# Product-key memory on one core: four of eight heads by dense weights over the streamed table instead of gathered rows

**Profile.** One profiled execution on the slowest core, in us unless ns is written; L12 is line 12 of the kernel. 1 busy time (PEld: TensorE's weight loads), 2 busy tenths in 40 slices (PEclk: granted clock), 3 DMA queues, 4 the chain that ended last, 5 costly groups with the idle time before them and its releaser, 6 DMA issues. The chain is left out here.

```text
span 6261.9 us, 56986 instructions
## 1 busy us (share of the span) xinstructions
PE 3202.4 (51%) x10896; PEld 2288.9 (37%) x10896; DVE 3460.5 (55%) x12104; ACT 2372.3 (38%) x7025; POOL 4528.0 (72%) x4624
## 2 busy tenths in 40 slices
PE   3113455566663345556664344556665334455557
PEld 1112233444442233344443233344444222334445
DVE  4654555655565556566656555566556555556332
ACT  1323333443443333344443333434444333344332
POOL 1777777777777777777777777777777777777750
PEclk9855555555555555555555555555555555555555
DMA  1212222223222212222321222222222222222220
GB/s 21 52 50 52 52 52 53 52 52 52 52 52 52 51 52 51 53 52 51 52 53 51 53 52 52 51 52 51 52 52 52 51 52 52 52 52 52 53 40 1
DMA packets 192720, 310.27 MB, mean 50 GB/s; under 512 B 117728, under 2 KB 118304, under 8 KB 192352
## 3 DMA queue, kind: packets, MB, share of 16 engines
q0 software_dynamic: 147584, 302.42, 20.4%
q1 hardware_dynamic: 39584, 2.87, 0.4%
q10 hardware_dynamic: 5184, 1.18, 0.1%
HBM read 304.98 MB, written 1.18 MB: 49 GB/s over the span
## 5 line engine op out<-in xcount | busy, mean ns | idle before, releaser
L453 POOL DMA_INDIRECT rows<-kv_table,row_i x4608 | 4521.3, 981 | 1531.3 <-issue 1317.9
L766 ACT ACTIVATE rows<-rows,row_w 128x128 f32<-128x128 f32 x4608 | 1396.3, 389 | 1838.1 <-ACTq L763 1838.0
L1007 DVE TENSOR_REDUCE kv<-rows 128x128 f32<-128x2048 f32 x288 | 1038.9, 3607 | 287.9 <-DVEq L1005 287.7
L503 PE MATMUL heads_ps<-vm,heads_probsT 128*128 128x64 f32 x2304 | 523.4, 407 | 971.1 <-PEq L501 964.2
L503 PEld LDWEIGHTS heads_ps<-vm,heads_probsT 128*128 128x128 f32 x2304 | 484.7, 313 | 1058.5 <-issue 1058.5
L477 PE MATMUL heads_ps<-kT,qmT 64*128 64x512 f32 (+3 forms) x960 | 685.4, 854 | 91.9 <-PEq L570 72.7
L879 DVE TENSOR_REDUCE heads_nmax<-heads_ps 128x1 f32<-128x256 f32 (+8 forms) x288 | 235.5, 818 | 381.4 <-DVEq L878 381.4
L687 ACT ACTIVATE heads_probsT<-heads_ps 128x512 f32<-128x512 f32 (+3 forms) x480 | 217.6, 482 | 550.5 <-ACTq L705 549.8
L477 PEld LDWEIGHTS heads_ps<-kT,qmT 64*128 64x128 f32 x960 | 259.9, 305 | 317.1 <-issue 290.4
L503 PE MATMUL select_ps<-v,select_probsT 128*128 128x64 f32 x1008 | 222.6, 410 | 270.7 <-PEq L497 270.7
L698 ACT ACTIVATE heads_probs<-heads_ps,heads_nmax 128x256 f32<-128x256 f32 (+8 forms) x288 | 227.6, 790 | 245.6 <-ACTq L697 243.7
(11 more groups left out here) (167 smaller groups left out, 5338.2 us busy)
## 6 DMA issues: line engine op xcount, KB each, us to landing
rows<-kv_table,row_i POOLq DMA_INDIRECT x4608
out<-outt ACTq DMA_DIRECT2D x36, 32.0 KB
patch<-x_in SPq DMA_DIRECT2D x64, 16.0 KB
w_s<-w SPq DMA_DIRECT2D x2, 256.0 KB, 4.1
posb<-pos SPq DMA_DIRECT2D x1, 256.0 KB, 3.0
b_s<-b SPq DMA_DIRECT2D x1, 256.0 KB, 4.3
keys_bd<-keysT SPq DMA_DIRECT2D x16, 8.0 KB, 1.7
wpk<-wq_pk SPq DMA_DIRECT2D x1, 128.0 KB, 3.2
```

Source lines behind the costliest of these rows:

```text
L453: pool.indirect_dma_start(out=rows[:, g % RING, r, :], out_offset=None, in_=kv_table, in_offset=bass.IndirectOffsetOnAxis(ap=row_i[:, i, g ...
L503: last = mm(t.M[:, 0:D], t.probsT[:, j * P:(j + 1) * P], v(j), start=(j == 0), stop=(j == n - 1))
L766: last = nc.scalar.activation(row, row, ACT.Copy, scale=row_w[:, i, g, r:r + 1])
L1007: step(V.tensor_reduce(kv[:, :, g, :], slot.rearrange("p r (w d) -> p w d r", w=2), AX.X, ALU.add))
```

**Old kernel.**

| what | value |
|---|---|
| time, median of 3 runs | 6262.58 us (6261.87 to 6263.69) |
| the profiled execution: its own time / its span | 6261.9 us / 6261.9 us |
| TensorE matmul / weight load busy | 3202.4 us (51%) / 2288.9 us (37%) |
| VectorE busy | 3460.5 us (55%) |
| ScalarE busy | 2372.3 us (38%) |
| GpSimd busy | 4528.0 us (72%) |
| DMA, mean share of 16 engines | about 0.2, 50 GB/s |

**Computes.**

```python
# HEADS 8, NUM_KEYS 64, PK_TOPK = FINAL_TOPK = 16, DIM 64; the table has 8*4096 rows
q = (x @ Wq_pk).reshape(b, n, 2, HEADS, 32).transpose(2, 0, 1, 3, 4)
sim = einsum('pbnhd,pkhd->pbnhk', q, pk_keys)            # 2 x 64 scores for a head
scores, idx = top_k(sim, 16)
index = idx[0][..., :, None] + 64 * idx[1][..., None, :]  # 256 pairs
score = scores[0][..., :, None] + scores[1][..., None, :]
final_scores, pk_idx = top_k(score, 16)
final_indices = take_along_axis(index, pk_idx)
w = softmax(final_scores)                                 # 16 weights for a token and a head
k = sum(w * keys_table[final_indices + head * 4096]);  v = sum(w * values_table[...])
```

**Change tried.** Heads 0 to 3 are gathered as before, with two ring buffers. For heads 4 to 7 nothing is gathered. Instead the whole table of these heads (4 x 4096 rows of 512 bytes, 8.4 MB) is streamed through SBUF for every tile of 128 tokens, in 32 chunks of 512 slots with four buffers. For each chunk TensorE builds the score of every slot in PSUM (three bf16 matmuls that spread the two score halves, split into three bf16 parts, and a fourth that adds -1e30 to slots that were not chosen), ScalarE takes the exponential, and TensorE contracts the result, in f32, with the chunk. VectorE finds for each key of either half a rank and a reach, from which a comparison tells which slots are chosen. VectorE's sum of the gathered rows becomes four tensor_tensor additions. PSUM is divided anew: the head attention has three banks instead of five, so two heads are in flight only with up to 4 tiles of past tokens; two banks serve the lookup. Some buffers share space.

```diff
-RING = 4
+DENSE = 4
+SPARSE = HEADS - DENSE
+RING = 2
+KEPT = 3
+STREAM = 4
 EXPERTS, HID = 8, 128
 EPS = 1e-5
 BANK = 512
+DENSE_BLOCKS = SLOTS // P
+CHUNK = BANK // P
+CHUNKS = DENSE_BLOCKS // CHUNK
+HALVES = 2
+MATCHED = (KEYS - 1) * 32
...
+LOOKUP = [1, 1, 1] + DENSE * CHUNKS * [2] + [2, 1]
...
-    return 2 if n * P <= 2 * BANK else 1
+    return 2 if n * P <= BANK else 1
+def wide(n):
+    return n * P > 2 * BANK
...
             chains.append((at(gather, s + 1), 0, GATHER))
+            chains.append((at(lookup, s + 1), 0, LOOKUP))
...
-        x = scratch("heads", 5, 4 * BANK)
+        x = scratch("heads", 3, 2 * BANK)
+        x.tail = x.ps[:, NT * P:3 * BANK]
         y = scratch("select", 3, NT * P)
+        gelT = y.probsT[:, 0:EXPERTS * P].rearrange("p (e t) -> p e t", e=EXPERTS)
+        ysc = y.probs[:, 0:EXPERTS * D].rearrange("p (e d) -> p e d", e=EXPERTS)
+        lifted = ps("lifted_ps", [P, BANK])
+        found = ps("found_ps", [P, BANK])
...
+            def stream_tables(first):
+                for g in range(DENSE):
+                    for c in range(CHUNKS):
+                        r = c % STREAM
+                        if not first or g > 0 or c >= STREAM:
+                            sp.wait_ge(table_free[r], 1)
+                            sp.sem_inc(table_free[r], -1)
+                        sp.dma_start(table[:, r, :], slots[g, c]).then_inc(table_landed[r], 16)
...
-                    for g in range(HEADS):
+                    for g in range(SPARSE):
...
+            def lookup(_b, i):
+                k = i % KEPT
+                pe.wait_ge(above_ready, 1)
+                pe.sem_inc(above_ready, -1)
+                for g in range(DENSE):
+                    last = nc.tensor.transpose(lifted[:, g * P:(g + 1) * P],
+                                               above[:, k, g, :, :].rearrange("p w s -> p (w s)"), ident[:])
+                last.then_inc(above_turned, 1)
+                yield
+                yield
+                yield
+                def gathered(n):
+                    g, c = n // CHUNKS, n % CHUNKS
+                    pe.wait_ge(table_landed[n % STREAM], 16)
+                    pe.sem_inc(table_landed[n % STREAM], -16)
+                    if n == 0:
+                        pe.wait_ge(found_read, 1)
+                        pe.sem_inc(found_read, -1)
+                    for m in range(CHUNK):
+                        last = mm(found[:, g * P:(g + 1) * P], weight[:, n % 2, m * P:(m + 1) * P],
+                                  table[:, n % STREAM, m * P:(m + 1) * P], start=(c + m == 0),
+                                  stop=(c == CHUNKS - 1 and m == CHUNK - 1))
+                    return last
+                for n in range(DENSE * CHUNKS):
+                    g, c = n // CHUNKS, n % CHUNKS
+                    half = n * HALVES // CHUNKS
+                    if n == 0:
+                        pe.wait_ge(parts_ready, 1)
+                        pe.sem_inc(parts_ready, -1)
+                    else:
+                        pe.wait_ge(weight_ready, 1)
+                        pe.sem_inc(weight_ready, -1)
+                        if n * HALVES % CHUNKS == 0:
+                            pe.sem_inc(closed_free, 1)
+                    if n * HALVES % CHUNKS == 0:
+                        pe.wait_ge(closed_ready, 1)
+                        pe.sem_inc(closed_ready, -1)
+                    for m in range(CHUNK):
+                        o = lifted[:, m * P:(m + 1) * P]
+                        s = spread[:, c * CHUNK + m, :, :].rearrange("p e s -> p (e s)")
+                        for w in range(3):
+                            mm(o, s, part[:, w, g * P:(g + 1) * P], start=(w == 0), stop=False)
+                        j = 2 * ((c * CHUNK + m) % (DENSE_BLOCKS // HALVES))
+                        last = mm(o, closed[:, half % 2, j:j + 2, :].rearrange("p e s -> p (e s)"), barred[:],
+                                  start=False, stop=True)
+                    last.then_inc(lifted_ready, 1)
+                    if n > 0:
+                        gathered(n - 1).then_inc(table_free[(n - 1) % STREAM], 1)
+                    yield
+                pe.wait_ge(weight_ready, 1)
+                pe.sem_inc(weight_ready, -1)
+                pe.sem_inc(closed_free, 1)
+                n = DENSE * CHUNKS - 1
+                gathered(n).then_inc(found_ready, 1)
+                yield
+                yield
...
+                def turn():
 
                     pe.wait_ge(x.probs_ready, 1)
                     pe.sem_inc(x.probs_ready, -1)
+                    for j0 in range(0, n, 4):
+                        for j in range(j0, min(j0 + 4, n)):
+                            last = nc.tensor.transpose(x.ps[:, j * P:(j + 1) * P], x.probs[:, j * P:(j + 1) * P], ident[:])
+                        last.then_inc(x.probsT_ready, 1)
+                    pe.wait_ge(x.probsT_copied, -(-n // 4))
+                    pe.sem_inc(x.probsT_copied, -(-(-n // 4)))
+                def outcome(g, where):
+                    for j in range(n):
+                        last = mm(where[:, 0:D], x.probsT[:, j * P:(j + 1) * P], vm[:, j, g * D:(g + 1) * D],
+                                  start=(j == 0), stop=(j == n - 1))
+                    last.then_inc(x.ctx_ready, 1)
+                for g in range(sets):
+                    head_scores(g, range(n))
+                yield
+                yield
+                for g in range(HEADS):
+                    if sets == 2:
+                        context(x, lambda j: vm[:, j, g * D:(g + 1) * D], n, g % sets * BANK, first=(g == 0))
+                        if g + sets < HEADS:
+                            head_scores(g + sets, range(n))
+                    elif wide(n):
+                        turn()
+                        if g + 1 < HEADS:
+                            head_scores(g + 1, range(8))
+                        outcome(g, x.tail)
+                        if g + 1 < HEADS:
                             pe.wait_ge(x.ctx_read, 1)
                             pe.sem_inc(x.ctx_read, -1)
+                            head_scores(g + 1, range(8, n))
+                    else:
+                        turn()
+                        if g + 1 < HEADS:
+                            head_scores(g + 1, range(n))
+                        if g > 0:
+                            pe.wait_ge(x.ctx_read, 1)
+                            pe.sem_inc(x.ctx_read, -1)
+                        outcome(g, x.M)
...
+            def lookup(_b, i):
+                k = i % KEPT
+                act.wait_ge(above_turned, 1)
+                act.sem_inc(above_turned, -1)
+                copy(part[:, 0, :], lifted[:], part_high)
+                yield
+                act.wait_ge(part_left, 1)
+                act.sem_inc(part_left, -1)
+                copy(part[:, 1, :], left, part_mid)
+                yield
+                yield
+                for n in range(DENSE * CHUNKS):
+                    act.wait_ge(lifted_ready, 1)
+                    act.sem_inc(lifted_ready, -1)
+                    nc.scalar.activation(weight[:, n % 2, :], lifted[:], ACT.Exp).then_inc(weight_ready, 1)
+                    yield
+                yield
+                act.wait_ge(found_ready, 1)
+                act.sem_inc(found_ready, -1)
+                for g in range(DENSE):
+                    last = nc.scalar.activation(
+                        kv[:, :, SPARSE + g, :], found[:, g * P:(g + 1) * P].rearrange("p (w d) -> p w d", w=2), ACT.Copy,
+                        scale=w_inv[:, k, SPARSE + g:SPARSE + g + 1])
+                last.then_inc(found_kept, 1)
+                act.sem_inc(table_free[(DENSE * CHUNKS - 1) % STREAM], 1)
+                act.wait_ge(found_kept, 1)
+                act.sem_inc(found_kept, -1)
+                act.sem_inc(kv_ready, 1)
+                act.sem_inc(found_read, 1)
...
+            def by_key(w, fold):
+                both = work[:].rearrange("p (r k) -> p r k", k=DENSE * KEYS)
+                flat = [P, TOPK * DENSE, KEYS // 2, 2]
+                step(V.tensor_tensor(work[:].rearrange("p (r k t) -> p r k t", k=KEYS // 2, t=2),
+                                     code[:, w, :, :, :].rearrange("p r g t -> p (r g) t").unsqueeze(2).broadcast_to(flat),
+                                     names[:, w, :].rearrange("p (k t) -> p k t", t=2).unsqueeze(1).broadcast_to(flat),
+                                     ALU.bitwise_xor))
+                for n in (8, 4, 2):
+                    step(V.tensor_tensor(both[:, 0:n, :], both[:, 0:n, :], both[:, n:2 * n, :], fold))
+                return both[:, 0, :], both[:, 1, :]
...
+                kept = i % KEPT
+                V.tensor_tensor(above[:, kept, :, :, :],
+                                sims[:].rearrange("p (w g) s -> p g w s", w=2)[:, SPARSE:, :, :],
+                                top_v[:, :, 0:1].rearrange("p (w g) s -> p g w s", w=2)[:, SPARSE:, :, :]
```

(174 more changed lines are left out.)

162 lines of the change are left out of this document (88 added, 74 removed).

**Forecast.** GpSimd's gathers were taken to bound the kernel; after halving, TensorE would set a 143 us step (50 lookup, 60 rest, 33 waits). 36 steps, 5150 us, plus ends of about 450 gave 5600 us, range 4950 to 6550.

**Effect.** Change in run time: +6.6%.

The changed kernel took 6676.22 us (median of 4 runs, 6675.27 to 6680.04) against 6262.43 us (median of 4): a ratio of 1.066, 95% interval 1.065 to 1.068. It is slower by 414 us, where a gain was forecast.

A forecast was written before the change was run, and what follows sets the result against it.

The forecast's parts named there:

- GpSimd bounds the kernel before, and its gathers halve: Gathers on GpSimd: 128 of 1.27 us give a 162 us step, 5839 of 6262.6 us; the change halves that to 81.
- another engine will set the step: Step after the change: with GpSimd down to 81 us, TensorE was expected to decide, at 143 us a step.
- The other engines: ScalarE and VectorE: ScalarE level, losing 19 us a step and gaining about 19; VectorE near 95 us against 96.
- TensorE's lookup, 50 us a step: Lookup matmuls on TensorE: 30 + 60 = 90 us at a clock near 0.5, some 50 us with the clock mostly high.
- The rest of TensorE's work, 60 us: TensorE outside the lookup: busy 89 us a step before, forecast at 60 us with the clock mostly high.
- Waits of 33 us: TensorE waiting for VectorE and ScalarE: shallower PSUM split and fixed order add some 33 us a step.
- The ends: Ends of the pipeline outside the 36 steps: 420 us before, forecast at about 450 us after.
- three-bank split: Rival B of the experiments, head attention: three PSUM banks bring most of the loss, 30 us a step or more; no chance given.
- A stuck clock, 7800 us: TensorE's clock stays at 0.5: 179 us work and 25 waits a step, about 7800 us; slower overall had chance 0.25.
- VectorE's selection: Rival C of the experiments, VectorE: selection is the larger part, 6150 us or more without the lookup; no chance given.
- TensorE's work alone sets the step: Theory A of the experiments, TensorE: doubled contractions would add 19 to 29 us a step, giving 7350 to 7700 us.

**Why the prediction was wrong.**

The prediction was 5600 us, and the kernel took 6676: slower by 6.6% where 11% faster was forecast. It went wrong mainly in one term: the lookup's work on TensorE was put at 50 us a step and took 75.5.

**The main cause.** Halving the gathers was worth only 1009 us, and everything that replaces them costs 1422 us, of which the lookup on TensorE is 878. With one part after the other, in this order:

| kernel | us | change |
|---|---|---|
| before | 6262 | |
| half of the gathers (with their scaling, sums and mapping) left out, no replacement | 5254 | -1009 |
| and the head attention in three PSUM banks instead of five | 5627 | +373 |
| and VectorE's new selection, two ring buffers for four, additions for reductions, shared buffers | 5798 | +171 |
| and the lookup, all of it: the change | 6676 | +878 |

The lookup on TensorE is the largest price; without it the change, with the memory half left out, would be 465 us faster than before. Had the lookup come without the other two prices, 6676 - 373 - 171 = 6132 us would be left if prices simply add. No run showed that, and the kernel can't have it: the lookup's two PSUM banks are those that the head attention gave up, and it needs the ranks and reaches of the new selection.

**GpSimd bounds the kernel before, and its gathers halve: right.** A step was 164 us with 128 gathers of 1.27 us. After, 64 gathers take (2463.4 + 690.9) / 2304 = 1.37 us each, 88 us a step, and GpSimd waits for others. But the sentence that "another engine will set the step" is only half of it. With half of the gathers and no replacement the step is still 136.5 us, and no engine is over 63% busy: TensorE works 88 us of it and waits 48, for ScalarE's copies and VectorE's layer norms above all. GpSimd's 162 us had hidden that floor, only 28 us lower.

**The other engines: right.** ScalarE was forecast level and is (2450 against 2372 us), VectorE was put near 95 us a step and is at 3312.6 / 36 = 92.

**TensorE's lookup, 50 us a step: the step that failed; it took 75.5.** First and most, the count. One f32 matmul of the program leaves two records, so the contraction is 256 records a step, and the forecast priced 128. They took 38.6 us a step, and half of that, 19 us, is what the forecast had left out. The row that its price of 0.235 us came from shows it: the first matmul of the experts is made 8 times for each of 36 tiles, 288 times, and the row counts x576. Second, the clock was to be high for most of it; it was 0.80 on average. The clock and the prices of single records share the other 6 of the 25 us. This split is an estimate: it takes half of the records at the clock that all of them had. By terms it comes out alike: the contraction was 30 of the 90 us that the forecast scaled down to 50, so some 17 against 38.6 measured; the bf16 matmuls some 33 against 37. For the scale of the clock: at the full one the records follow one another every 0.112 us (f32) and 0.056 us (bf16), which gives 256 x 0.112 + 512 x 0.056 = 57 us; at the half one every 0.213 and 0.107 us, 109 us; 75.5 lies between.

**The rest of TensorE's work, 60 us: right**, 58. In the changed kernel without its lookup the same work takes 86.3 us a step at a clock of 0.52; with the lookup the clock is 0.80. So of the lookup's 75.5 us the rest of TensorE's work gives back 28.4, and 22.2 go into waits that shrink from 63.6 to 41.4; 24.8 us a step remain.

**Waits of 33 us: too few, 41.4.** The ends were put at 450 us beside 36 steps. Counted in that way they are 563 - 175 = 388, so this term was too high. (From the kernel before to the changed one they grew by 50 us: 21 before the first tile's keys, 28 behind the last tile's, where the three-bank split alone adds 27.) Sum: 36 x 174.7 + 388 = 6677 us, where 36 x 143 + 450 = 5598 was forecast. A step is 31.7 us longer than forecast, 25.5 from the lookup and 8.4 from the waits, less 2.1 from the rest, each rounded; 36 x 31.7 = 1141 us, less 62 from the ends.

**A stuck clock, 7800 us, named as the way to the other side: not what happened.** The clock rose, from 0.54 to 0.80, and the loss came all the same.

**Rivals.** The three-bank split costs 373 us, measured without the lookup, and VectorE's selection with what comes along with it 171: real prices, but together they leave a gain of 465 us. That TensorE's work alone sets the step fell too: with every contraction made twice the kernel took 7161 us, 13.8 us a step for 28.3 us of records, as waits shrank by 11. And with three quarters of the contractions left out it took 6808 us, more than with all of them: the clock fell from 0.80 to 0.70, the rest of TensorE's work and the spread matmuls took 15 us a step longer, and the waits grew by 10, mostly for the exponentials and comparisons of the lookup. A step of this kernel is TensorE's work at the clock that goes with it, plus waits that shrink by some of what is added.

Open is what share of the 48 us of waits in the kernel without replacement comes from the order and what from the low clock of the work that others wait for; no run set the clock by itself. Open too is how the 171 us divide between the selection and what changed with it.

**What to carry to other kernels.**

The busy time of the bounding engine tells what a step costs, not what it would cost without it: before work is moved off a bound, leave that work out and time the kernel, and you have what a replacement that costs nothing would win. Here it was 1009 us, and the count of gathers had suggested 64 x 1.27 us a step, 2900 in all. Then price the replacement against that number, with everything that makes room for it (PSUM banks, selection), and count records of the trace, not matmuls of the program. The number is not a strict bound: here the replacement also raised the clock and gave back 28 us a step of TensorE's other work.

**What the runs showed of the hardware.**

- Leaving out 192 of the lookup's 768 matmul records of a step made the kernel 2% slower (6808 us against 6676): the granted clock went from 0.80 to 0.70, and the waits from 41.4 to 51.8 us a step. The mean time of a remaining contraction record went from 0.151 to 0.258 us. That is more than the 0.213 of the half clock in a train, so it is not the clock alone: a train of eight records has become a pair.
- In every trace here the clock has only the two levels 0.5 and 1.0; the figures between are averages. The Trainium skill, "TensorE: Matmul & The Clock Gate", section "HAM oscillation — how this bites in real kernels", tells of a kernel whose clock fell in the waits between its bursts of matmuls. The traces agree in direction: 0.54 with waits of 79 us in a step of 164, 0.80 with 41 in 175, 0.84 with 31 in 189. The time waited is not all: with 48 us in a step of 136, in the kernel with half of the gathers and no lookup, the clock was 0.55, and with 55 in 157, with a quarter of the table, 0.61.
- An f32 matmul of 128 columns is two records of 0.112 us at full clock, against one of 0.056 for bf16, four times the time. The Trainium skill, "FP8 and Floating Point Precision", section "TensorE Precision Notes", gives true FP32 four passes through the array; the trace agrees in the time, and shows them as two records.
- Streaming 8.4 MB a step beside the gathers went with a DMA share of 0.26 to 0.30, and TensorE waited for a landed chunk 2.6 us in all. A gather was busy 1.07 us beside the stream and 1.04 in the same kernel without stream and lookup.
